# Routed experts of a mixture layer: weights as the stationary operand, tokens as the moving one, the last 42 hidden units packed

## Chip, cores and metric

One core of one Trainium2 chip runs the whole program in one launch; seven cores are idle. The metric is device time in microseconds of that core. The profiled execution is one more run of the same program, taken by the hardware profiler. Engines are named TensorE (PE in the profile, PEld for its loads of stationary tiles), VectorE (DVE), ScalarE (ACT), GpSimd (POOL) and SyncE (SP). All data are fp32.

## What is computed

One layer of a language model for 16 sequences of 256 tokens, 256 features wide: an adaptive embedding, an attention block with a triangular solve, and a mixture of experts. Only the last part is touched:

```python
gate = x @ Wg.T + routing_bias                 # x: layer-normed rows, (16, 256, 256); 8 experts
_, top_idx = top_k(gate, 4)
weights = softmax(gate over the chosen 4)      # 0 elsewhere
out = swiglu(x, Ws1, Ws2, Ws3)                 # the shared expert
h1, h2 = x @ W1[e].T, x @ W2[e].T              # 682 hidden units each
out += sum over e of weights[e] * ((sigmoid(h1) * h1 * h2) @ W3[e].T)
```

## The kernel before

The program runs five stages one after another; each is a block in which the five engines have instruction streams of their own and meet at semaphores. `Signal` counts rises of one semaphore; `wait(eng, n, signal, k)` holds engine `eng` until the k-th rise of round n (k = 0: all rises of the rounds before n).

*The router's stage* (`route_and_share`, a loop of 16 iterations of 256 tokens) norms the rows, writes them to `xn_scratch`, chooses four experts for each token, scatters token numbers and weights into a list by expert, and computes the shared expert. In each iteration SyncE also loads a sixteenth of the eight routed experts' weights with two DMAs (L1603 and L1604) into `W12` (gate and value weights, `[128, 8, 2, 2, 684]`) and `W3` (`[114, 8, 6, 256]`), where all of them stay for the last stage. They stand in SyncE's order between the load of the next rows, `h2s`, and the wait for the iteration's sum.

*The experts' stage* (`experts`) goes through 135 tiles of 128 tokens, sorted by expert; `tile` and `expert` are tables that a register load reads (`value_load`). For tile n:

- VectorE copies the token numbers into `gidx` (`tokens_in`), GpSimd gathers the rows into `xs` by an indirect DMA (L1943), TensorE transposes them (`rows_T`, two into `pX`), and ScalarE copies them to `xT` once `up_v` of the tile before has risen, since `xT` has one buffer.
- TensorE computes the gate half, `up(n, e, 0, pH, up_h)`: `xT` is stationary (128 features by 128 tokens), 341 weight columns move, two pieces times two chunks of features. ScalarE takes the silu. The value half, into `pV`, is the same, and VectorE multiplies both to `g` (`hidden_of`): tokens on the partitions, 682 units in the free dimension.
- TensorE transposes `g` in six tiles of 114 units (`hidden_T`, into `pT`); ScalarE and VectorE copy them to `hT` (`features`); TensorE multiplies, `hT` stationary and 256 columns of `W3` moving (`down_of`, into `pD`).
- VectorE scales by the routing weight to `y` (`weighed`), GpSimd adds `y` into `sum_scratch` by an indirect DMA (L1951), waits for its landing and raises `added`. `tokens_out(n)` on VectorE (copies `sidx` and `wcol`) waits for `added` of tile n - 1.

The order of TensorE's work is written out in `step(n, last)`; with `last` the tile before it is: up h of n, `hidden_T` of n - 1, `rows_T` of n + 1, up v of n, `down_of` of n - 1.

## Time and profile before

| | us |
|---|---|
| median of 3 runs | 3016.67 (2998.12 to 3017.98) |
| the profiled execution | 3006.48 |
| its span in the trace, first to last instruction | 3004.8 |
| mean granted clock of TensorE over the span | 0.907 |
| the experts' stage, by the timeline | about 1880 to 2990 |

A slice of the profile is read against the span, which is 1.7 us shorter than the profiled execution's time. The profiled execution lies 10.2 us under the median. A granted clock of 1.00 is 2.4 GHz.

### The profile page before, as it was taken

How to read it: one execution, taken by the hardware profiler on the slowest of the kernel's cores; microseconds unless marked ns; L12 is line 12 of the kernel's file. 1: busy time of each engine (PE TensorE's matmuls, PEld its weight loads, DVE VectorE, ACT ScalarE, POOL GpSimd, SP SyncE). 2: the span in 40 equal slices, each digit the busy share in tenths (PEclk: the TensorE clock that was granted, in tenths of full speed). 3: DMA queues.
4: the chain of work that ended last, by engine and by line, in shares of the span. 5: the costliest groups of instructions: out<-in, count | busy, mean ns of one | idle time of the engine just before them, and what ended most of it. 6: DMA issues, size and time to landing. Idle time of an engine off the chain costs nothing. (4 is left out here: it accounts for less than half of the span.)

```text
span 3004.8 us, 83561 instructions
## 1 busy us (share of the span) xinstructions
PE 2572.1 (86%) x28894; PEld 2024.5 (67%) x28895; DVE 1362.8 (45%) x3798; ACT 1005.2 (33%) x2181; POOL 1203.6 (40%) x1219
## 2 busy tenths in 40 slices
PE   4877782488888898888869897999999999999996
PEld 3555552377777777777657776677777777777774
DVE  3555553475666576576534444222222222222221
ACT  3666560144344444344333332121221221221221
POOL 4444441644444454453424343333333333333332
PEclk9899885697889898898889998999999999999998
DMA  2333336354445455454543332111121121121123
GB/s 48 102 100 98 97 98 124 69 116 92 99 103 115 88 110 109 92 110 99 108 125 99 98 101 77 29 33 33 32 33 33 31 33 33 32 33 32 33 33 79
DMA packets 435402, 225.94 MB, mean 75 GB/s; under 512 B 284955, under 2 KB 417520, under 8 KB 433090
## 3 DMA queue, kind: packets, MB, share of 16 engines
q1 hardware_dynamic: 399618, 180.35, 24.1%
q0 software_dynamic: 35584, 42.43, 9.2%
q8 instruction: 185, 3.03, 0.4%
q14 instruction: 15, 0.12, 0.0%
HBM read 138.94 MB, written 87.95 MB: 76 GB/s over the span
## 5 line engine op out<-in xcount | busy, mean ns | idle before, releaser
L1999 PE MATMUL pD<-W,hT 114*128 x1620 | 374.3, 381 | 6.3 <-DVE hT L2055 6.3
L1999 PEld LDWEIGHTS pD<-W,hT 114*128 114x128 f32 x1620 | 309.0, 191 | 68.6 <-issue 6.6
L1982 PE MATMUL pH<-W,xT 128*128 x1080 | 333.5, 451 | 1.3 <-ACT xT L2082 1.3
L1982 PE MATMUL pV<-W,xT 128*128 x1080 | 332.0, 450 | 0.0
L2087 ACT ACTIVATE sl<-pH 128x682 f32<-128x682 f32 x135 | 99.8, 739 | 616.5 <-PE pH L1982 616.5
L1429 ACT ACTIVATE Ps<-pS,nm 128x224 f32<-128x224 f32 (+7 forms) x512 | 166.6, 377 | 406.3 <-DVE nm L1281 406.3
L1982 PEld LDWEIGHTS pH<-W,xT 128*128 128x128 f32 x1080 | 205.1, 190 | 89.0 <-issue 3.3
L1160 PE MATMUL pS<-KS,Qh 64*64 64x32 f32 (+7 forms) x2048 | 213.1, 317 | 41.1 <-issue 40.8
L1982 PEld LDWEIGHTS pV<-W,xT 128*128 128x128 f32 x1080 | 194.3, 190 | 78.6
L1951 POOL DMA_INDIRECT sum_scratch<-y,sidx x135 | 215.0, 1593 | 70.5 <-issue 70.5
L2055 DVE COPY hT<-pT 114x256 f32<-114x256 f32 x135 | 57.3, 424 | 342.7 <-PE pT L1991 342.7
L2050 DVE TENSOR_TENSOR g<-sl,pV 128x682 f32<-128x682 f32 x135 | 116.9, 866 | 201.6 <-PE pV L1982 201.6
L1160 PEld LDWEIGHTS pS<-KS,Qh 64*64 64x64 f32 x2048 | 132.6, 146 | 77.6 <-issue 72.9
L1942 POOL TENSOR_TENSOR step<-zero 128x1 f32<-128x1 f32 x137 | 26.7, 195 | 389.2 <-DMA sum_scratch<-y,sidx 375.3
L1281 DVE TENSOR_REDUCE nm<-pS 128x2 f32<-128x64 f32 (+7 forms) x256 | 115.7, 452 | 125.8 <-PE pS L1171 124.4
L1668 PE MATMUL pU<-xT,W12s 128*114 128x256 f32 x768 | 171.9, 384 | 0.0
L237 POOL DMA_INDIRECT E<-in_emb,idx x152 | 145.9, 960 | 53.7 <-issue 53.6
L1943 POOL DMA_INDIRECT xs<-xn_scratch,gidx x137 | 136.6, 997 | 69.6 <-issue 68.6
L1162 PE MATMUL pK<-KS,Hb 64*64 64x128 f32 (+6 forms) x1792 | 160.6, 299 | 1.1 <-issue 1.0
L1186 PE MATMUL pT<-ident,Ps 128*128 128x128 f32 (+3 forms) x776 | 140.7, 311 | 22.6 <-issue 20.7
L1092 PE MATMUL pO<-Fw,Fwb 64*64 64x32 f32 x2304 | 106.8, 258 | 58.5 <-DMA Fwb<-heads_scratch 52.3
L1668 PEld LDWEIGHTS pU<-xT,W12s 128*114 128x114 f32 x768 | 137.1, 180 | 28.7
(275 smaller groups left out, 5390.9 us busy)
## 6 DMA issues: line engine op xcount, KB each, us to landing
heads_scratch<-FT SPq DMA_DIRECT2D x16, 1536.0 KB, 5.1
Fs<-heads_scratch SPq DMA_DIRECT2D x36, 512.0 KB, 5.2
W<-in_w SPq DMA_DIRECT2D x16, 684.0 KB
Fw<-heads_scratch SPq DMA_DIRECT2D x19, 512.0 KB, 5.1
Qb<-heads_scratch SPq DMA_DIRECT2D x72, 128.0 KB, 4.8
Wb<-heads_scratch SPq DMA_DIRECT2D x72, 128.0 KB, 4.5
xt_scratch<-NPs SPq DMA_DIRECT2D x72, 128.0 KB, 2.9
lane_M<-xt_scratch SPq DMA_DIRECT2D x18, 512.0 KB, 5.5
```

Of the source, the lines that this page charges most:

```text
L237: pool.indirect_dma_start(out=E[:, a, EO[i]:EO[i] + EW[i]], out_offset=None, in_=emb[i], in_offset=bass.IndirectOffsetOnAxis(ap=idx[:, a, ...
L1160: mm(pS[pair(1 - i), b, g % 2, 0:w], Qh[pair(i), e % 2, g, :, :], KS[pair(i), e % 2, g, 0:w], start=(g % 2 == 0), stop=False)
L1162: mm(pK[pair(i), b, g % 2, 0:w], Hb[pair(i), e % 2, g, :, :], KS[pair(i), e % 2, g, 0:w], start=(g % 2 == 0), stop=False)
L1186: last = pe.transpose(pT[0:w, g, :], Ps[:, e % 2, g, P * second:P * second + w], ident3[:])
L1281: dve.tensor_reduce(out=nm[:, e % 2, 2 * b:2 * b + 2], in_=pS[:, b, :, 0:CH * (c + 1)], axis=X, op=ALU.max, negate=True).then_inc(peak[b]. ...
L1429: last = act.activation(Ps[:, e % 2, g, 0:CH * (c + 1)], pS[:, b, g % 2, 0:CH * (c + 1)], ACT.Exp, bias=nm[:, e % 2, g:g + 1])
L1668: last = mm(pU[0:HT, t % 4, m, :], W12s[:, c, m, t * HT:(t + 1) * HT], xT[:, c, :], start=(c == 0), stop=(c == KC - 1))
L1943: pool.indirect_dma_start(out=xs[:], out_offset=None, in_=xn_d, in_offset=bass.IndirectOffsetOnAxis(ap=gidx[:], axis=0)).then_inc(gathered ...
L1951: pool.indirect_dma_start(out=acc_d, out_offset=bass.IndirectOffsetOnAxis(ap=sidx[:], axis=0), in_=y[:], in_offset=None, compute_op=ALU.ad ...
L1982: last = mm(bank[:, i, 0:HH], xT[:, c, :], W12[:, DS(e, 1), c, m, i * HH:(i + 1) * HH].rearrange("p o n -> p (o n)"), start=(c == 0), stop ...
L1999: last = mm(pD[:, 0:D], hT[:, t, :], W3[:, DS(e, 1), t, :].rearrange("p o n -> p (o n)"), start=(t == 0), stop=(t == NHT - 1))
L2050: dve.tensor_tensor(g[:, 0:HF].rearrange("p (i n) -> p i n", i=2), sl[:], pV[:, :, 0:HH], ALU.mult).then_inc(hidden.sem, 1)
```

## The change

In the experts' stage the weights become the stationary operand and `xT` the moving one. The 682 hidden units of each half are cut into five full tiles of 128 and a rest of 42. Units come out on the partitions, so that `g` is already laid out for the product that follows, in which tiles of `g` are stationary and 128-column halves of `W3` move (`pD` gets two banks, one for each half of the 256 output columns). The rests of both halves share one stationary tile, gate at columns 0 to 41 and value at 64 to 105, with zeros between; their product is `pR`, the silu goes to partitions 64 to 105, and the product of the two is written twice, to partitions 0 and 64 of `gr`, for two matmuls with 42 rows each at row offsets 0 and 64.

The stationary tiles of a matmul are addressed from `Wh`, `Wv` and `Wr`, into which VectorE copies the current expert's weights anew for each tile (2 x 768, 2 x 640 and 128 columns of 128 partitions). `hidden_T`, `features`, `pT` and `hT` are gone, and TensorE's step becomes: up h, up rest, down of n - 1, `rows_T` of n + 1, up v. VectorE's loop gets a new order. In the router's stage the weights are laid out in tiles of 128 units, with ten DMAs in each iteration, and GpSimd clears the zero columns ahead of the loop.

```diff
+NW = HF // P
+HR = HF - NW * P
+W_LOADS = 20
...
-            up_share, down_share = NE * KC // B, NE * NHT // B
-            w12_parts, w3_parts = w12.rearrange("p e (c n) -> p (e c) n", c=KC), w3.rearrange("p e (t n) -> p (e t) n", t=NHT)
-            W12_parts, W3_parts = W12[:].rearrange("p e c m n -> p (e c) (m n)"), W3[:].rearrange("p e t n -> p (e t) n")
-            with sp.Fori(0, B) as it:
-                wait(sp, it, normed, NA)
-                sp.dma_start(rows_of(xn_d, it), xn[:]).then_inc(xn_out.sem, 16)
-                sp.dma_start(h2s[:], rows_of(h2_d, (it + 1) % B)).then_inc(h2_in.sem, 16)
-                sp.dma_start(W12_parts[:, DS(it * up_share, up_share)], w12_parts[:, DS(it * up_share + KC, up_share)]).then_inc(w_in.sem, 16)
-                sp.dma_start(W3_parts[:, DS(it * down_share, down_share)], w3_parts[:, DS(it * down_share + NHT, down_share)]).then_inc(w_in.sem, 16)
-                wait(sp, it, summed, 1)
-                sp.dma_start(hres[:], rows_of(h2_d, (it + 1) % B)).then_inc(res_in.sem, 16)
-                sp.dma_start(rows_of(acc_d, it), acc[:]).then_inc(stored.sem, 16)
+            w12_parts = w12.rearrange("p e (c m n) -> p e c m n", c=KC, m=2)
+            w3_parts = w3.rearrange("p e (t n) -> p e t n", t=NHT)
...
+            pieces = []
+            for j in range(NW):
+                at = P * j
+                while at < P * (j + 1):
+                    rows = min(HT - at % HT, P * (j + 1) - at)
+                    pieces.append((j, at - P * j, at // HT, at % HT, rows))
+                    at += rows
+            def load_part(e, c):
+                for m in range(2):
+                    for to, of, units in ((m * (NW + 1) * P, 0, NW * P), (NW * P + 64 * m, NW * P, HR)):
+                        sp.dma_start(W12[:, DS(e, 1), c, to:to + units].rearrange("p o n -> p (o n)"),
+                                     w12_parts[:, DS(e + 1, 1), c, m, of:of + units].rearrange("p o n -> p (o n)")).then_inc(w_in.sem, 16)
+                for j, p0, i, r0, rows in pieces[5 * c:5 * (c + 1)]:
+                    sp.dma_start(W3[p0:p0 + rows, DS(e, 1), j, :].rearrange("p o n -> p (o n)"),
+                                 w3_parts[r0:r0 + rows, DS(e + 1, 1), i, :].rearrange("p o n -> p (o n)")).then_inc(w_in.sem, 16)
+                r0 = NW * P - (NHT - 1) * HT
+                sp.dma_start(W3r[64 * c:64 * c + HR, DS(e, 1), :].rearrange("p o n -> p (o n)"),
+                             w3_parts[r0:r0 + HR, DS(e + 1, 1), NHT - 1, P * c:P * (c + 1)].rearrange("p o n -> p (o n)")).then_inc(w_in.sem, 16)
+            sp.wait_ge(rest_zero.sem, rest_zero.count(2))
+            with sp.Fori(0, NE) as e:
+                for c in range(KC):
+                    it = e * KC + c
+                    wait(sp, it, normed, NA)
+                    sp.dma_start(rows_of(xn_d, it), xn[:]).then_inc(xn_out.sem, 16)
+                    sp.dma_start(h2s[:], rows_of(h2_d, (it + 1) % B)).then_inc(h2_in.sem, 16)
+                    load_part(e, c)
+                    wait(sp, it, summed, 1)
+                    sp.dma_start(hres[:], rows_of(h2_d, (it + 1) % B)).then_inc(res_in.sem, 16)
+                    sp.dma_start(rows_of(acc_d, it), acc[:]).then_inc(stored.sem, 16)
             sp.wait_ge(cleared.sem, cleared.count(48))
             sp.wait_ge(xn_out.sem, xn_out.count(16 * B))
...
+            pool.memset(W12[:, :, :, NW * P:(NW + 1) * P], 0.0).then_inc(rest_zero.sem, 1)
+            pool.memset(W3r[:], 0.0).then_inc(rest_zero.sem, 1)
             pool.wait_ge(cleared.sem, cleared.count(48))
...
-        sl = sb("sl5", [P, 2, HH])
-        g = sb("g5", [P, NHT * HT])
-        hT = sb("hT5", [HT, NHT, P])
...
+        Wh, Wv = sb("Wh5", [P, KC, (NW + 1) * P]), sb("Wv5", [P, KC, NW * P])
+        Wr = sb("Wr5", [P, P])
+        sl = sb("sl5", [P, NW * P])
+        slr = sb("slr5", [P, P])
+        g = sb("g5", [P, NW * P])
+        gr = sb("gr5", [P, P])
...
-        pH = ps("pH5", [P, 2, 512])
-        pV = ps("pV5", [P, 2, 512])
-        pT = ps("pT5", [P, 2, 512])
...
+        pH, pV = [ps(name, [P, 2, 512])[:].rearrange("p b n -> p (b n)")[:, 0:NW * P] for name in ("pH5", "pV5")]
+        pR = ps("pR5", [P, 512])[:, 0:P]
         pX = ps("pX5", [P, 512])
-        pD = ps("pD5", [P, 512])
+        pD = ps("pD5", [P, 2, 512])
...
-            def up(n, e, m, bank, signal):
-                for i in range(2):
+            def up(W, dst, signal):
+                for j in range(NW):
                     for c in range(KC):
-                        last = mm(bank[:, i, 0:HH], xT[:, c, :], W12[:, DS(e, 1), c, m, i * HH:(i + 1) * HH].rearrange("p o n -> p (o n)"),
-                                  start=(c == 0), stop=(c == KC - 1))
+                        last = mm(dst[:, j * P:(j + 1) * P], W[:, c, j * P:(j + 1) * P], xT[:, c, :], start=(c == 0), stop=(c == KC - 1))
                 last.then_inc(signal.sem, 1)
-            def hidden_T(n):
+            def up_rest():
+                for c in range(KC):
+                    last = mm(pR, Wh[:, c, NW * P:(NW + 1) * P], xT[:, c, :], start=(c == 0), stop=(c == KC - 1))
+                last.then_inc(up_r.sem, 1)
+            def down_of(n, e):
                 wait(pe, n, hidden, 1)
-                wait(pe, n, ht_a, 0)
-                wait(pe, n, ht_v, 0)
-                for t in range(NHT):
-                    last = pe.transpose(pT[0:HT, t // 4, t % 4 * P:(t % 4 + 1) * P], g[:, t * HT:(t + 1) * HT], ident5[:])
-                last.then_inc(ht_p.sem, 1)
-            def down_of(n, e):
-                wait(pe, n, ht_a, 1)
-                wait(pe, n, ht_v, 1)
+                wait(pe, n, hidden_r, 2)
+                wait(pe, n, w_r, 1)
                 wait(pe, n, scaled, 0)
-                for t in range(NHT):
-                    last = mm(pD[:, 0:D], hT[:, t, :], W3[:, DS(e, 1), t, :].rearrange("p o n -> p (o n)"), start=(t == 0), stop=(t == NHT - 1))
+                for j in range(NW):
+                    for x in range(2):
+                        mm(pD[:, x, 0:P], g[:, j * P:(j + 1) * P], W3[:, DS(e, 1), j, x * P:(x + 1) * P].rearrange("p o n -> p (o n)"), start=(j == 0), stop=False)
+                for x in range(2):
+                    r = slice(64 * x, 64 * x + HR)
+                    last = mm(pD[:, x, 0:P], gr[r, :], Wr[r, :], start=False, stop=True)
                 last.then_inc(down.sem, 1)
             def expert_of(n):
                 return pe.value_load(expert[0:1, DS(n, 1)], min_val=0, max_val=NE - 1)
             def step(n, last):
-                e = expert_of(n)
                 wait(pe, n, xt, 1)
+                wait(pe, n, w_h, 1)
                 wait(pe, n, silu, 0)
-                up(n, e, 0, pH, up_h)
+                up(Wh, pH, up_h)
+                wait(pe, n, hidden_r, 0)
+                up_rest()
                 if last is not None:
-                    e_last = expert_of(last)
-                    hidden_T(last)
+                    down_of(last, expert_of(last))
                 rows_T(n + 1)
-                up(n, e, 1, pV, up_v)
-                if last is not None:
-                    down_of(last, e_last)
+                wait(pe, n, w_v, 1)
+                wait(pe, n, hidden, 0)
+                up(Wv, pV, up_v)
             rows_T(0)
             step(0, None)
             with pe.Fori(0, NTILES - 1) as it:
                 step(it + 1, it)
-            hidden_T(NTILES - 1)
             down_of(NTILES - 1, expert_of(NTILES - 1))
...
+            def expert_of(n):
+                return dve.value_load(expert[0:1, DS(n, 1)], min_val=0, max_val=NE - 1)
+            def weights_h(n, e):
+                wait(dve, n, up_r, 0)
+                dve.tensor_copy(Wh[:], W12[:, DS(e, 1), :, 0:(NW + 1) * P].rearrange("p o c n -> p (o c) n")).then_inc(w_h.sem, 1)
+            def weights_v(n, e):
+                wait(dve, n, up_v, 0)
+                dve.tensor_copy(Wv[:], W12[:, DS(e, 1), :, (NW + 1) * P:].rearrange("p o c n -> p (o c) n")).then_inc(w_v.sem, 1)
+            def weights_r(n, e):
+                wait(dve, n, down, 0)
+                dve.tensor_copy(Wr[:], W3r[:, DS(e, 1), :].rearrange("p o n -> p (o n)")).then_inc(w_r.sem, 1)
+            def rest_of(n):
+                wait(dve, n, silu_r, 1)
+                wait(dve, n, down, 0)
+                for x in range(2):
+                    dve.tensor_tensor(gr[64 * x:64 * x + HR, :], slr[64:64 + HR, :], pR[64:64 + HR, :], ALU.mult).then_inc(hidden_r.sem, 1)
             def hidden_of(n):
                 wait(dve, n, up_v, 1)
                 wait(dve, n, silu, 1)
-                wait(dve, n, ht_p, 0)
-                dve.tensor_tensor(g[:, 0:HF].rearrange("p (i n) -> p i n", i=2), sl[:], pV[:, :, 0:HH], ALU.mult).then_inc(hidden.sem, 1)
-            def features(n):
-                wait(dve, n, ht_p, 1)
-                wait(dve, n, down, 0)
-                dve.tensor_copy(hT[:, 4:NHT, :], pT[0:HT, 1, 0:(NHT - 4) * P].rearrange("p (t n) -> p t n", n=P)).then_inc(ht_v.sem, 1)
+                dve.tensor_tensor(g[:], sl[:], pV, ALU.mult).then_inc(hidden.sem, 1)
             def weighed(n):
                 wait(dve, n, down, 1)
                 wait(dve, n, w_col, 1)
                 wait(dve, n, added, 0)
-                dve.tensor_scalar(y[:], pD[:, 0:D], wcol[:, 0:1], None, ALU.mult).then_inc(scaled.sem, 1)
+                dve.tensor_scalar(y[:].rearrange("p (x n) -> p x n", x=2), pD[:, :, 0:P], wcol[:, 0:1], None, ALU.mult).then_inc(scaled.sem, 1)
             tokens_in(0)
             tokens_in(1)
             tokens_in(2)
+            dve.wait_ge(w_in.sem, w_in.count(16 * W_LOADS * NE))
+            e, e_next = expert_of(0), expert_of(1)
+            weights_h(0, e)
+            weights_v(0, e)
+            weights_h(1, e_next)
+            weights_r(0, e)
+            rest_of(0)
             hidden_of(0)
             with dve.Fori(0, NTILES - 1) as it:
-                features(it)
+                e, e_next = expert_of(it + 1), expert_of(it + 2)
+                weights_v(it + 1, e)
                 tokens_in(it + 3)
+                tokens_out(it)
+                weights_h(it + 2, e_next)
+                weighed(it)
+                weights_r(it + 1, e)
+                rest_of(it + 1)
                 hidden_of(it + 1)
-                tokens_out(it)
-                weighed(it)
             tokens_out(NTILES - 1)
-            features(NTILES - 1)
             weighed(NTILES - 1)
...
@@ -2084,22 +2144,21 @@
             def silu_of(n):
                 wait(act, n, up_h, 1)
                 wait(act, n, hidden, 0)
-                act.activation(sl[:], pH[:, :, 0:HH], ACT.Silu).then_inc(silu.sem, 1)
-            def features(n):
-                wait(act, n, ht_p, 1)
-                wait(act, n, down, 0)
-                act.activation(hT[:, 0:4, :].rearrange("p t n -> p (t n)"), pT[0:HT, 0, :], ACT.Copy).then_inc(ht_a.sem, 1)
+                act.activation(sl[:], pH, ACT.Silu).then_inc(silu.sem, 1)
+            def silu_rest(n):
+                wait(act, n, up_r, 1)
+                wait(act, n, hidden_r, 0)
+                act.activation(slr[64:64 + HR, :], pR[0:HR, :], ACT.Silu).then_inc(silu_r.sem, 1)
             rows_T(0)
             silu_of(0)
+            silu_rest(0)
             rows_T(1)
             with act.Fori(0, NTILES - 1) as it:
                 silu_of(it + 1)
-                features(it)
+                silu_rest(it + 1)
                 rows_T(it + 2)
...
-        W12 = sb("W12", [P, NE, KC, 2, NHT * HT])
-        W3 = sb("W3", [HT, NE, NHT, D])
...
+        W12 = sb("W12", [P, NE, KC, (2 * NW + 1) * P])
+        W3 = sb("W3", [P, NE, NW, D])
+        W3r = sb("W3r", [P, NE, P])
```

## Rows read from the trace of the kernel before

**Rows 1.** The page, part 1: busy us of each engine and its instructions.

```profile
PE 2572.1 (86%) x28894; PEld 2024.5 (67%) x28895; DVE 1362.8 (45%) x3798; ACT 1005.2 (33%) x2181; POOL 1203.6 (40%) x1219
```

**Rows 2.** Window's us; busy us (x) of PE, PEld, DVE, ACT, POOL; granted clock; DMA; GB/s.

```profile
2300.00:2400.00 100.00, 100.00 (x448) 76.25 (x447) 27.89 (x75) 20.00 (x37) 37.00 (x50) 1.00 0.19 32
```

**Rows 3.** The chain of waits, one period of the expert stage: start us, us, what.

```profile
2488.87 2.30 PE pH L1982 x8
2491.17 0.66 PE pT L1991 x6
2491.82 0.22 PE pX L1976 x2
2492.04 2.29 PE pV L1982 x8
2494.34 2.59 PE pD L1999 x12
```

**Rows 4.** Timeline of one tile: start us, us, engine, line, what, [idle before, releaser].

```profile
2499.94 2.46 PE L1982 MATMUL pV<-W,xT 128*128 x8
...
2502.23 2.75 PE L1999 MATMUL pD<-W,hT 114*128 x12
...
2503.55 1.00 POOL L1943 DMA_INDIRECT xs<-xn_scratch,gidx  x1 [0.49 <-issue]
...
2505.03 0.48 DVE L2061 TENSOR_SCALAR y<-pD,wcol 128x256 f32<-128x256 f32 x1 [1.21 <-PE pD L1999]
...
2506.51 1.59 POOL L1951 DMA_INDIRECT sum_scratch<-y,sidx  x1 [0.51 <-issue]
...
2510.98 0.19 POOL L1942 TENSOR_TENSOR step<-zero 128x1 f32<-128x1 f32 x1 [2.87 <-DMA sum_scratch<-y,sidx]
```

**Rows 5.** TensorE's timeline, router stage: narrow matmuls with full stationary tiles, first and last.

```profile
1660.23 0.37 PE L1677 MATMUL pP<-topmask,ones 128*128 128x8 f32 x2
...
1660.90 0.37 PE L1680 MATMUL pP<-topmask,ones 128*128 128x8 f32 x2
```

**Rows 6.** TensorE's timeline, second tile of the expert stage, none before it to bring down.

```profile
1889.24 2.46 PE L1982 MATMUL pV<-W,xT 128*128 x8
1892.41 2.56 PE L1982 MATMUL pH<-W,xT 128*128 x8 [0.71 <-ACT xT L2082]
```

**Rows 7.** TensorE's timeline, first stage: full-height passes, 32-row passes, full-height passes.

```profile
305.53 0.88 PE L552 MATMUL pE<-ident,Em 128*128 128x128 f32 x6 [1.07 <-DVE Em L302]
306.33 1.13 PE L583 MATMUL pX<-xAT,wB_s 32*128 32x256 f32 x4
307.39 4.54 PE L560 MATMUL pE<-projT_s,ET 128*128 128x256 f32 x12
```

**Rows 8.** One line of VectorE, SBUF to SBUF: durations in ns, min/median/max.

```profile
L347 DVE TENSOR_SCALAR cv<-wpad,conv_s x34: 342/816/890, 47.1 to 436.5; 128x256 f32<-128x256 f32 x34
```

**Rows 9.** Timeline, first tile of the expert stage.

```profile
1885.19 3.99 PE L1982 MATMUL pH<-W,xT 128*128 x8 [0.56 <-ACT xT L2082]
...
1888.96 0.15 DVE L2036 CAST gidx<-slots 128x1 int32 x1 [4.31 <-DMA xs<-xn_scratch,gidx]
```

**Rows 10.** Timeline, the last product of the expert stage.

```profile
2984.36 0.48 DVE L2061 TENSOR_SCALAR y<-pD,wcol 128x256 f32<-128x256 f32 x1 [5.33 <-PE pD L1999]
```

**Rows 11.** Timeline, one iteration of the router stage: SyncE's weight loads, TensorE's wait.

```profile
1650.28 0.37 SPq L1603 DMA_DIRECT2D W<-in_w  x1
...
1650.97 0.31 SPq L1604 DMA_DIRECT2D W<-in_w  x1
...
1659.60 0.66 PE L1649 MATMUL pX<-ident,xn 128*128 128x128 f32 x4 [1.94 <-DVE xn L1711]
```

**Rows 12.** Timeline, end of the router stage: VectorE and a DMA issue of GpSimd.

```profile
1866.52 0.97 POOL L1636 DMA_INDIRECT slot_scratch<-pair,addr  x1 [0.30 <-issue]
...
1869.12 1.29 DVE L1832 TENSOR_TENSOR past<-nth,end 1x1096 f32<-1x1096 f32 x1
1869.31 1.94 POOL L1636 DMA_INDIRECT slot_scratch<-pair,addr  x1 [0.30 <-issue]
```

More of the change, by code:

```diff
@@ L1869, in route_and_share, with experts @@
     return [(moved, B), (carried, B + 1), (xt_p, B + 1), (xt, B + 1), (silu, NHT * B), (hidden, NHT * B), (up, NHT * B), (down, B)]
-def experts(nc, sems, loaded, consts, before, empty, W12, W3, w_in, tile, expert, xn_d, acc_d, slot_d, out):
-    HH = HF // 2
+def experts(nc, sems, loaded, consts, before, empty, W12, W3, W3r, w_in, tile, expert, xn_d, acc_d, slot_d, out):
     with ExitStack() as ctx:
@@ L2027, in _ @@
             dve.wait_ge(loaded.sem, loaded.count(16 * 2))
[L2028 removed]
+            dve.wait_ge(consts.sem, consts.count(3))
             def tile_of(n):
@@ L2118, in mixture @@
         before = route_and_share(nc, sems, loaded, consts, h2_rows, t["w12"], t["w3"], t["wg"], t["bias"], t["token_ids"], t["firsts"], t["pads"],
[L2119 to L2120 removed]
+                                 (t["tiles"], t["nth"], t["upto"], t["firsts"].unsqueeze(0)), W12, W3, W3r, w_in, carry, tile, expert, xn_d, acc_d, slot_d)
+        experts(nc, sems, loaded.onward(16 * 9), consts.onward(8), before, t["pads"][:, 0:2], W12, W3, W3r, w_in, tile, expert, xn_d, acc_d, slot_d, out)
 def kernel(**inputs):
```

20 lines of the change are left out of this document (8 added, 12 removed).

## Prediction

> **What bounds the kernel now.** I read the page's list of engines first: TensorE is busy 2572.1 of 3004.8 us, VectorE 1362.8, GpSimd 1203.6 [rows 1]. The change touches the stage of the routed experts and, ahead of it, the weight loads of the router's stage. In the expert stage a window of 100 us has TensorE busy for all of it at a granted clock of 1.00 (2.4 GHz) [rows 2]; the seven other windows between 2100 and 2900 us are alike. The chain of waits says what the period is made of: up pH 2.30, transposes pT 0.66 and pX 0.22, up pV 2.29, down pD 2.59, in sum 8.06 us for each of 135 tiles, with no other engine in it [rows 3]. So here everything that TensorE gains or loses counts whole, and the timeline shows what else has to fit in between [rows 4]: GpSimd gathers (0.49 + 1.00), waits for y, issues its add 1.0 us after y's end (5.03 + 0.48 to 6.51), spends 1.59 on it and is released 2.88 later (8.10 to 10.98). VectorE has 2.2 us of work in a period (27.9 per 100 us [rows 2]).
>
> **The passes.** One fp32 matmul is two passes (8 pH records for 4 matmuls), and each pass loads its stationary tile anew. What a pass costs: 2.30 / 8 = 0.287 us at 341 moving columns, 2.59 / 12 = 0.216 at 256, a transpose 0.66 / 6 = 0.109 at 128 [rows 3]. That is 0.83 ns a column plus 2 or 3 ns. With 8 moving columns and a 128-column stationary tile a pass doesn't fall below (0.90 - 0.23) / 6 = 0.112 us [rows 5], so the load alone sets that floor. At 128 moving columns both limits meet: 0.109 to 0.112. I take 0.112, as nothing says that a load is slowed by a stream beside it (at 256 columns it is wholly hidden). Removed per tile are 8 + 8 + 12 passes and six transposes: 2.30 + 2.29 + 2.59 + 0.66 = 7.84 us. Added are gate half 20 passes, rest 4, value half 20, down 20 + 4: 68 passes at 0.112 = 7.6 us. The pX pair stays. So dropping the transposes wins 0.66 us, and splitting into narrow passes gives 0.4 back: **-0.24 us a tile**, -0.4 at 0.109. "Standing" weights are no saving by themselves: every tile loads them all again.
>
> **The restart.** The order on TensorE changes from up h, transposes, rows_T, up v, down to up h, rest, down, rows_T, up v. ScalarE's copy pX to xT waits for up_v of the same tile, since xT has one buffer, and the next up h waits for that copy. Before, 2.59 us of down stood between up v and up h and hid it. Now nothing does, in each tile. The trace has this case once at full clock, in the stage's second tile, which has no down ahead of it: pV starts at 1889.24 and pH at 1892.41, with idle time ended by ACT xT; that is 3.17 us against 2.29 from pV to pD in the steady state (2499.94 to 2502.23). The eight pH passes there also last 2.56 instead of 2.46, as the first waits for its own weights [rows 4, 6]. Cost: 3.17 - 2.29 + 0.10 = **+0.98 us a tile**. The bounds are 0.88 (the new first pass gets its weights sooner) and 1.1.
>
> **The packed 42.** Their two down matmuls use rows 0 to 41 and 64 to 105, so the array goes from full height to half height and back. The nearest rows are in the first stage: six full transposes start at 305.53, four 32-row passes at 306.33, full-height ones at 307.39, all at the lengths of full clock [rows 7]. By the paces above these ten passes take 6 x 0.109 + 4 x 0.216 = 1.52 us; they take 1.86, so 0.34 for one switch there and back. Against that, a pass on the other row group can run beside its neighbour: of four passes one may vanish, -0.11. I take **+0.23 us**; the ends are -0.11 (no switch, overlap) and +0.40 (a full switch both ways, no overlap). The Trainium skill, in "TensorEngine Tiling (Array Packing)", Key Properties, says that changing the tiling mode drains TensorE; by that rule the switch costs in both directions, and by its neighbouring rule that tiles work independently the overlap is real. The trace agrees with the first, at 0.34 us for the pair.
>
> **Sum for the steady part.** 8.06 - 0.24 + 0.98 + 0.23 = 9.03; with the paces unrounded (68 x 0.1117 = 7.60) it is 9.0, **+0.94 us a tile**. 134 tiles follow the first: **+126 us**.
>
> **Work beside it, costed at nothing.** VectorE gains three copies. A one-scalar operation on 256 columns takes 342 ns at its quickest from SBUF [rows 8] and 0.48 us from PSUM (y) [rows 4]; the 0.14 between is half of 256 columns at 1.04 ns, so SBUF to SBUF goes two columns a step. With 0.15 of start the copies take 0.96 (2 x 768), 0.82 (2 x 640) and 0.22 us; at one column a step they would be 1.75, 1.5 and 0.28. With g (0.15 + 640 x 1.04 ns = 0.82), y 0.48, three small ones of 0.15 and two of 0.28 for the rest, VectorE has 4.3 us (5.8) of 9.0. What is queued behind its waits: weights_h stands behind tokens_out, which waits for the last add. That ring is y to add 1.0 + add 1.59 + landing 2.88 + small copies and a register load 0.8 + weights_h 0.96 + y 0.48 = 7.7 us, 1.3 under 9.0; the next up h needs w_h some 2.4 us after it comes. hidden(n) is ready 0.9 us into a step and down wants it at 3.7. weights_v has over 5 us. GpSimd's own ring, gather 1.7 + add 2.3 + landing 2.9 = 6.9, fits too. ScalarE's added silu of 42 rows lies under down. If a cover goes, its excess over 9.0 is paid 134 times.
>
> **The stage's start.** VectorE copies no weights before it has placed three gathers, the last at 1888.96; two register loads (0.5 each, estimated from GpSimd's 0.49) and 0.96 of copy put up h at about 1891.2, instead of 1885.19 [rows 9]. Then one step of 20 + 4 passes, partly at 1.2 GHz, rows_T and up v: about +7 us up to tile 1. **The end.** Tile 1's pH at 1892.41 plus 134 periods of 8.06 gives 2972.4 [rows 6]; the last y starts at 2984.36, 12 us later, as VectorE stands at tokens_out behind the last add before it can copy hT [rows 10]. After the change down needs only hidden, and y follows the add's landing: about 6 (the landing comes some 5 us into the step, as on GpSimd's ring, and then the small copies). So -6; the two cancel.
>
> **The router's stage.** Per iteration two weight DMAs become ten. SyncE needs 0.7 us for each (1650.28 to the next at 1650.97), so 7 us, to about 1657.3. What it waits for next is the iteration's sum, and that comes after a down which is still behind the pX of 1659.60; so the 7 us are hidden, and cost what exceeds some 10 us if not. hres and the store of acc are behind them but not due earlier. TensorE's wait there, 1.94 us an iteration, ends at xn, which hangs on h2in, issued ahead of the loads [rows 11]. If smaller loads disturb it more or less, that is up to 1 us x 16 either way; I take 0. GpSimd's two memsets come before the loop and before SyncE reaches it.
>
> **Result.** The profiled execution took 3006.5 us (span 3004.8), 10 below the median of 3016.7 and inside 2998 to 3018. 3006.5 + 126 + 1 = **3133 us**, 4% slower.
>
> **Rivals.**
> (a) The port between VectorE and GpSimd binds. For: the cv operation takes 342 ns at its quickest and 816 in the median [rows 8], and a GpSimd DMA issue that overlaps VectorE's past took 1.94 instead of 0.97 [rows 12]. The copies' 2.0 us would make GpSimd's ring 6.9 + 2.0 = 8.9, still under 9.0, and one issue held up by 0.97 VectorE's 7.7 + 1.0 = 8.7. With weights_h at one column a step as well it is 9.5: +0.5 x 134, about 3200. The Trainium skill, "SBUF — State Buffer", SBUF: two separate sides, calls this pair of ports an exclusive lock, and says fp32 copies inside SBUF starve GpSimd's descriptors; the 1.94 agrees with it.
> (b) Load and stream of a 128-by-128 pass don't overlap fully. They are never seen together at these sizes outside transposes. A third of overlap lost is +0.04 x 68 = 2.7 us a tile: 3490. Against: the floor of 0.112 doesn't move.
> (c) The other side: the saved transposes win. Without exposed copy and with the overlap a step is 8.06 - 0.24 - 0.11 = 7.7: -47 us, 2960. It decides at a restart plus switch below 0.24 us; but the copy has to lie between up v and up h, and where it did, TensorE idled 0.71 us ahead of 1892.41 [rows 6]. It needs xT to be free sooner than the code allows.
> (d) In between: restart and switch together cost only about as much as the passes give, 3006 +- 30.
>
> **Chances.** Forecast with its bounds 0.67 (step 8.5 to 9.3: 3066 to 3175), (a) 0.15, (b) 0.06, (c) 0.04, (d) 0.08. A step of 8.5 is 0.109 passes and -0.11 for the packing, 59 us above 3007, so the low end is 3066; the high end takes in (a) at 3205. About 1% is what a measurement of this kernel tells from no change. Faster 0.04, same 0.06, slower 0.90.
>
> **What would show it.** In the changed trace: the chain with 68 narrow passes of 0.109 to 0.112 us at clock 1.00; pH preceded by 0.7 us idle, ended by ACT xT; the first pass of the packed pair and the pX after it about 0.15 to 0.2 late; Wh copies of 0.96 and Wv of 0.82; GpSimd waiting for VectorE's signals or for pX, not the reverse. It is wrong if pH is preceded by no idle time, if the wait there ends on DVE Wh, if the clock falls in the new gaps, or if pass pace is above 0.12.

## The result, and the profile after

The changed kernel takes **3133.9 us** in the median of 4 runs (3118.7 to 3150.6), the kernel before 3007.4 (4 runs, 2994.7 to 3018.0): a ratio of **1.0434, interval 1.0385 to 1.0484**, so slower. The profiled execution of the changed kernel took 3118.7 us (span 3115.8), 112.2 more than the one of before.

Where the 112 us are, by three stretches that SyncE's queue cuts off (its first load of the router's stage, its load of the slots ahead of the experts, the end of the span):

| stretch | before | after | difference |
|---|---|---|---|
| up to the router's stage (nothing in it is changed) | 1505.0 | 1495.6 | -9.4 |
| router's stage | 371.1 | 378.4 | +7.3 |
| experts' stage | 1128.7 | 1241.8 | **+113.1** |
| outside the span | 1.7 | 2.9 | +1.2 |

And the experts' stage, by the starts of up h: first row numbers to tile 1's up h 12.53 and 20.35 us (+7.8); from tile 1 to tile 134, 133 periods of 8.057 and 8.902 us (+112.4); from the last up h to the end 40.8 and 33.5 us (-7.3).

The page of the changed kernel, part 1, answers to [rows 1]. TensorE has 16 us more work, the span has 111 more:

```profile
PE 2587.7 (83%) x33484; PEld 2246.2 (72%) x33485; DVE 1638.5 (53%) x4339; ACT 967.4 (31%) x2181; POOL 1208.1 (39%) x1220
```

The same window as [rows 2]: TensorE was busy for 100.00 us of 100 and is now for 92.23, at the same granted clock of 1.00. VectorE's 27.89 became 48.00, and it is still half idle.

```profile
2300.00:2400.00 100.00, 92.23 (x791) 87.54 (x791) 48.00 (x112) 15.44 (x34) 33.10 (x44) 1.00 0.18 29
```

The chain of waits, one period, answers to [rows 3]. There the chain stayed on TensorE; here it leaves it after pV, goes through ScalarE's copy of the rows, and comes back:

```profile
2485.89 2.49 PE pH L2016 x20
2488.39 0.45 PE pR L2021 x4
2488.83 2.23 PE pD L2031 x20
2491.07 0.42 PE pD L2034 x4
2491.49 0.37 PE pX L2010 x2
2491.86 2.25 PE pV L2016 x20
2494.10 0.02 issue
2494.12 0.02 ACTq L71
2494.14 0.04 issue
2494.18 0.39 ACT xT L2142
2494.58 0.22 issue
2494.79 2.49 PE pH L2016 x20
```

The timeline of a tile, answers to [rows 4, 6]. The copy xT is released by pV and ends TensorE's wait of 0.70 us; VectorE's copies (Wv, Wh, Wr) and GpSimd's two DMA issues lie beside, the issues at the lengths of before, 0.99 and 1.59:

```profile
2500.59 2.40 PE L2016 MATMUL pV<-xT,Wv 128*128 128x128 f32 x20
2500.84 0.22 DVE L2094 COPY Wr<-W3r 128x128 f32 x1
...
2501.60 0.99 POOL L1977 DMA_INDIRECT xs<-xn_scratch,gidx  x1 [0.49 <-issue]
...
2502.98 1.59 POOL L1985 DMA_INDIRECT sum_scratch<-y,sidx  x1 [0.17 <-issue]
2503.09 0.38 ACT L2142 ACTIVATE xT<-pX 128x256 f32<-128x256 f32 x1 [4.69 <-PE pV L2016]
...
2503.70 2.49 PE L2016 MATMUL pH<-xT,Wh 128*128 128x128 f32 x20 [0.70 <-ACT xT L2142]
2504.98 0.83 DVE L2090 COPY Wv<-W 128x1280 f32 x1 [1.04 <-issue]
...
2507.66 0.15 DVE L2077 CAST sidx<-slots 128x1 int32 x1 [1.43 <-POOLq L1988]
...
2507.95 0.96 DVE L2086 COPY Wh<-W 128x1536 f32 x1
```

### The profile page after: what moved, and what is told of

It reads as the page before. It is cut to its first block and busy times, and to the rows that moved or that the text cites. A ratio compares the mean times of both kernels' runs of the same rounds, so it can differ in the third digit from the quotient of the medians.

```text
span 3115.8 us, 94187 instructions
## 1 busy us (share of the span) xinstructions
PE 2587.7 (83%) x33484; PEld 2246.2 (72%) x33485; DVE 1638.5 (53%) x4339; ACT 967.4 (31%) x2181; POOL 1208.1 (39%) x1220
## 5 line engine op out<-in xcount | busy, mean ns | idle before, releaser
L2016 PE MATMUL pH<-xT,Wh 128*128 128x128 f32 x2700 | 338.7, 281 | 101.4 <-ACT xT L2142 94.6
L2016 PEld LDWEIGHTS pH<-xT,Wh 128*128 128x128 f32 x2700 | 313.6, 193 | 126.6 <-issue 126.6
L2031 PE MATMUL pD<-W,g 128*128 x2700 | 323.6, 275 | 1.1 <-DVE g L2105 1.1
L2016 PE MATMUL pV<-xT,Wv 128*128 128x128 f32 x2700 | 323.6, 275 | 0.0
L2031 PEld LDWEIGHTS pD<-W,g 128*128 128x128 f32 x2700 | 312.3, 192 | 1.3 <-issue 1.3
L2016 PEld LDWEIGHTS pV<-xT,Wv 128*128 128x128 f32 x2700 | 312.2, 192 | 0.0
L2142 ACT ACTIVATE xT<-pX 128x256 f32<-128x256 f32 x136 | 52.1, 383 | 657.4 <-PE pV L2016 630.6
L2147 ACT ACTIVATE sl<-pH 128x640 f32<-128x640 f32 x135 | 95.1, 704 | 390.8 <-PE pH L2016 390.8
L2105 DVE TENSOR_TENSOR g<-sl,pV 128x640 f32<-128x640 f32 x135 | 110.9, 821 | 187.7 <-PE pV L2016 187.7
L2090 DVE COPY Wv<-W 128x1280 f32 x135 | 112.2, 831 | 140.4 <-issue 140.4
```

The lines of the kernel that those rows point to most:

```text
L2016: last = mm(dst[:, j * P:(j + 1) * P], W[:, c, j * P:(j + 1) * P], xT[:, c, :], start=(c == 0), stop=(c == KC - 1))
L2031: mm(pD[:, x, 0:P], g[:, j * P:(j + 1) * P], W3[:, DS(e, 1), j, x * P:(x + 1) * P].rearrange("p o n -> p (o n)"), start=(j == 0), stop=False)
L2090: dve.tensor_copy(Wv[:], W12[:, DS(e, 1), :, (NW + 1) * P:].rearrange("p o c n -> p (o c) n")).then_inc(w_v.sem, 1)
L2142: act.activation(xT[:].rearrange("p c n -> p (c n)"), pX[:, 0:D], ACT.Copy).then_inc(xt.sem, 1)
```

## The experiments

Each is read by its period first, then by the length of the experts' stage, and only then by the total time, since the stages ahead of the experts scatter (the experts' stage starts anywhere between 1872 and 1920 us in these profiles). The period is the mean over 133 tiles, the stage runs from the slots' load to the end of the span. The ratio is to the kernel before on the same chip.

| kernel | period us | experts' stage us | median us | ratio to before |
|---|---|---|---|---|
| before, first and second profile | 8.057, 8.057 | 1128.7, 1130.6 | 3007 to 3027 | 1 |
| changed | 8.902 | 1241.8 | 3133.9 | 1.0434 (1.0385 to 1.0484) |
| r_restart | 7.937 | 1111.1 | 3010.0 | 0.9979 (0.9943 to 1.0015) |
| r_full | 8.778 | 1225.5 | 3128.2 | 1.0340 (1.0263 to 1.0418) |
| r_fullwide | 8.703 | 1214.5 | 3125.8 (one run) | |
| r_all | 7.741 | 1085.3 | 2988.0 | **0.9876** (0.9802 to 0.9950) |
| r_n64 | 8.849 | 1234.2 | 3156.6 (one run) | |
| r_order | 7.998 | 1125.4 | 3020.7 | 0.9976 (0.9952 to 0.9999) |
| r_order_all | 7.779 | 1096.1 | 2995.5 | **0.9886** (0.9839 to 0.9933) |
| r_copies | 8.902 | 1241.0 | 3141.7 | 1.0412 (1.0333 to 1.0490) |
| r_all_ring | 8.292 | 1160.8 | 3073.3 (one run) | |
| r_loads | 8.902 | 1240.8 | 3140.5 (one run) | |

**r_restart: two buffers for the turned rows.** ScalarE's copy for tile n now waits for up v of tile n - 2, the last reader of its buffer.

```
-        xT = sb("xT5", [P, KC, P])
+        xT = sb("xT5", [P, 2, KC, P])
...
-            with pe.Fori(0, NTILES - 1) as it:
-                step(it + 1, it)
+            with pe.Fori(0, (NTILES - 1) // 2) as it:
+                step(it * 2 + 1, it * 2, 1)
+                step(it * 2 + 2, it * 2 + 1, 0)
...
-                wait(act, n, up_v, 0)
+                if free is not None:
+                    wait(act, free, up_v, 0)
...
+                rows_T(it * 2 + 2, 0, it * 2 + 1)
```

> The turned rows (xT) get two buffers, so that ScalarE copies the next tile's rows while TensorE still reads this tile's in the second half of up; nothing else changes. My theory (the restart: up v can no longer start, nor end, before the copy of the next rows, so each step pays 0.97 us between the last pass of up v and the first of the next up h): the period of a tile falls from 8.90 to 7.93 us, the 134 steps give 130 us, and the time is about 3005 us (2995 to 3015), which is also the time of the kernel before. Rival (a ring of VectorE or GpSimd stands right behind: the copies of the weights, the row numbers and the add of the last tile): the period falls only to that ring, 8.2 to 8.6 us, and the time is 3040 to 3095 us. Rival (the restart is only where a slower ring's wait shows): no change, 3134 us. The pass itself stays at 0.112 us.

The stage lost 130.7 us, and the median of 3010.0 lies in the range that was expected. The chain no longer leaves TensorE. Its pieces keep their lengths, except that pH's piece falls from 2.49 to 2.23: it now starts where up v's last pass hands over, and its first pass is no longer late.

```profile
2487.51 2.23 PE pH L2016 x20
2489.74 0.45 PE pR L2021 x4
2490.19 2.23 PE pD L2031 x20
2492.42 0.42 PE pD L2034 x4
2492.85 0.37 PE pX L2010 x2
2493.22 2.23 PE pV L2016 x20
2495.45 2.23 PE pH L2016 x20
```

So it is the restart that made the change slower: without it, the new form of the products is 0.12 us a tile quicker than the old one and, by the whole kernel's time, not told apart from it. Both rivals fall: the period dropped by the whole 0.965 us, so no other ring of waits is longer than 7.94 us.

**r_full: the last 42 units without packing.**

```
-        gr = sb("gr5", [P, P])
+        gr = sb("gr5", [P, 2, P])
+            pool.memset(gr[:], 0.0).then_inc(consts.sem, 1)
...
-                    r = slice(64 * x, 64 * x + HR)
-                    last = mm(pD[:, x, 0:P], gr[r, :], Wr[r, :], start=False, stop=True)
+                    last = mm(pD[:, x, 0:P], gr[:, x, :], Wr[:], start=False, stop=True)
```

> Only the last 42 hidden units of down change: the two 42-row products that sit in two row groups of the array become two full-height products against tiles filled up with zeros; four passes as before, no change of the array's mode. Theory (the mode switch costs more than running side by side gains): the two boundaries cost 0.13 us a tile by the trace, so the period falls from 8.90 to 8.77 us and the time by 17 us to about 3116 us (ratio 0.9945). By the value I forecast with, 0.23 us, it would be -31 us. Rival (the packing pays or is neutral, the 0.13 us belongs to the wait for the tokens' rows or to reading down's PSUM): no change or up to 15 us slower, since two passes of 0.112 us no longer overlap.

The stage lost 16.3 us, the period 0.124. In the whole kernel's time 16 us are not told from scatter, and the median of 3128.2 misses the expected 3116. The chain has 0.45 and 0.22 us where the packed form has 0.42 and 0.37:

```profile
2493.45 0.45 PE pD L2034 x4
2493.90 0.22 PE pX L2011 x2
```

But a piece of the chain runs to the modelled end of its last pass, so it can't say where inside the stretch the time goes. The starts of the passes can. TensorE's timeline from down's last full-height pass to the first pass of up v, in narrow windows, with packing:

```profile
2490.79 0.28 PE L2031 MATMUL pD<-W,g 128*128 x1
2490.99 0.38 PE L2034 MATMUL pD<-Wr,gr 42*128 42x128 f32 x2
2491.21 0.28 PE L2034 MATMUL pD<-Wr,gr 42*128 42x128 f32 x2
2491.42 0.44 PE L2010 MATMUL pX<-ident,xs 128*128 128x128 f32 x2
2491.69 0.28 PE L2016 MATMUL pV<-xT,Wv 128*128 128x128 f32 x1
```

and without:

```profile
2493.18 0.28 PE L2032 MATMUL pD<-W,g 128*128 x1
2493.29 0.61 PE L2034 MATMUL pD<-Wr,gr 128*128 128x128 f32 x4
2493.74 0.38 PE L2011 MATMUL pX<-ident,xs 128*128 128x128 f32 x2
2493.95 0.28 PE L2017 MATMUL pV<-xT,Wv 128*128 128x128 f32 x1
```

Without packing every start is 0.112 or 0.109 us behind the one before, and the stretch takes 0.777 us. With packing it takes 0.901 (0.900 to 0.904 in 130 tiles), although its four passes start two by two, 0.007 us apart. Each pair runs side by side, so two of the four passes vanish, which is worth 2 x 0.112 = 0.22 us. The switch to half height and back must then cost 0.124 + 0.224 = 0.35 us. About 0.19 of it lies on the way in: the first pair starts 0.205 us behind the last full-height pass, and the second 0.21 behind the first, where 0.112 is the pace. The other 0.15 lies on the way out: the first transpose starts 0.21 us behind the second pair, and the second one 0.165 behind the first instead of 0.109.

**r_fullwide: down with 256 moving columns besides.**

```
-                    for x in range(2):
-                        mm(pD[:, x, 0:P], g[:, j * P:(j + 1) * P], W3[:, DS(e, 1), j, x * P:(x + 1) * P].rearrange("p o n -> p (o n)"), start=(j == 0), stop=False)
+                    mm(pD[:, 0, 0:D], g[:, j * P:(j + 1) * P], W3[:, DS(e, 1), j, :].rearrange("p o n -> p (o n)"), start=(j == 0), stop=False)
```

> Full-height last products (as in the run that changed them alone, period 8.78 us) and down with five products of 256 moving columns in place of ten of 128, one PSUM bank. Theory (only the sum of the passes counts, 10 x 0.215 against 20 x 0.112 us): period 8.70 us, 0.2% less time than with the full-height products alone, about 3115 us, inside what runs scatter, so that the chain's down piece of 2.16 instead of 2.23 us is what tells. Rival (both halves of down in one bank, read by VectorE while the next down starts, cost a wait that two banks hid): a gap ahead of down and a period of 8.8 to 9.1 us.

The period fell by 0.075 us more, to the expected 8.70, the stage lost another 11.0 us, and no gap opened ahead of down. (The one run took 3125.8 us where about 3115 was expected, inside what runs scatter.)

```profile
2484.07 2.16 PE pD L2031 x10
2486.23 0.44 PE pD L2033 x4
2486.67 0.22 PE pX L2011 x2
```

**r_all: the three edits together.** Its diff is the three above.

> Three edits on the changed kernel at once: two buffers for the turned rows, the last 42 hidden units of down as two full-height products against zero-filled tiles (no packing of two row groups), and the ten products of down with 128 moving columns replaced by five with 256, in one PSUM bank. Theory: 0.97 us of restart, 0.13 us of the packed pair and 20 passes of 0.112 against 10 of 0.215 us (0.09 us) all lie on TensorE's path; the period falls from 8.90 to about 7.73 us and the time to 2977 us (2965 to 2995), 1% under the kernel before. Rival (VectorE's ring of 7.7 us, GpSimd's of 6.9, as I reckoned them for the forecast, are in fact longer, since the profile of the changed kernel shows the last add waited for by VectorE): it stops at 7.9 to 8.3 us, 3000 to 3050 us.

The three single savings, 130.7 + 16.3 + 11.0 = 158.0 us of the stage, came to 156.5 together, so they hardly share anything. This version beats the kernel before, by 1.2% (interval 0.5% to 2.0%). TensorE is busy for the whole window again:

```profile
2300.00:2400.00 100.00, 100.00 (x780) 96.70 (x779) 54.06 (x130) 17.65 (x39) 52.43 (x52) 1.00 0.21 33
```

**r_n64: half the moving columns in up v.**

```
-                        last = mm(dst[:, j * P:(j + 1) * P], W[:, c, j * P:(j + 1) * P], xT[:, c, :], start=(c == 0), stop=(c == KC - 1))
+                        last = mm(dst[:, j * P:j * P + cols], W[:, c, j * P:(j + 1) * P], xT[:, c, 0:cols], start=(c == 0), stop=(c == KC - 1))
...
-                up(Wv, pV, up_v)
+                up(Wv, pV, up_v, P // 2)
```

> Up's value half moves only 64 of the 128 tokens' columns past each standing block of weights (the value products of the other 64 tokens are left out; the number of passes and loads stays). My theory (a pass of 128 columns stands on the load of its 128x128 tile, 0.112 us, and the stream of 128 columns at 0.83 ns would be 0.107 by itself): the pass stays at 0.112 us, up v at 2.25 us, the period at 8.90 us, the time within 0.3% of the changed kernel, 3125 us. Rival (the stream sets the pass, the load is hidden beside it): a pass of 0.055 us, up v 1.1 us, the period 7.8 us, the time about 2985 us.

```profile
2488.58 2.19 PE pV L2016 x20
```

Half the columns took 2.19 us instead of 2.25 for the same 20 passes. The difference, 0.054 us by the starts, comes once in the twenty: the second pass starts 0.058 us behind the first, and all others keep the 0.112. So the stream doesn't set the pace of a pass. Nor does the issuing of an instruction, as the packed passes start 0.007 us apart. What is left is the load of the stationary tile. The expected time was missed, 3156.6 for 3125, but not in this stage: it lost 7.6 us, while the router's stage ran at a granted clock of 0.84 and took 403.7, and the stages ahead of it took 1516 us instead of 1496.

**r_order: one buffer, another order.**

```
                 up(Wh, pH, up_h)
+                wait(pe, n, w_v, 1)
+                wait(pe, n, hidden, 0)
+                up(Wv, pV, up_v)
                 wait(pe, n, hidden_r, 0)
                 up_rest()
+                rows_T(n + 1)
                 if last is not None:
                     down_of(last, expert_of(last))
-                rows_T(n + 1)
-                wait(pe, n, w_v, 1)
-                wait(pe, n, hidden, 0)
-                up(Wv, pV, up_v)
...
-                wait(act, n, up_v, 0)
+                wait(act, n, up_r, 0)
```

with VectorE's steps as weights_v, weights_h, tokens_in, hidden_of (which now waits for down), rest_of, tokens_out, weighed, weights_r.

> The changed kernel with one buffer for the turned rows as it is, and the orders on TensorE and VectorE changed instead: up h, up v, the packed rest of up, the transposes of the next tile's rows, and then the last tile's down. ScalarE's copy of the next rows then waits for the rest of up and runs while down streams 2.65 us. Theory (the 0.97 us of restart is the place of the copy in the order and no other cost of standing weights): period 7.93 to 7.95 us, time about 3005 us, the same as with two buffers. Rival (a new wait comes in: the copies of both halves of the weights, 0.82 and 0.96 us, must now both land between the end of up v and the next up h, 3.3 us, and VectorE's g for this tile must wait for down to leave its buffer): a gap of 0.3 to 0.8 us a tile, period 8.2 to 8.7 us, 3045 to 3110 us.

The period of 8.00 is 0.90 under the changed kernel's with the same tiles in memory: the loss belonged to the place of the copy. Both expected values were missed by a little, 7.93 to 7.95 us and 3005 us (3020.7; the kernel before took 3025.2 on this chip). A tile takes 7.982 us in the median, 0.045 over that with two buffers: up h now follows the packed pair, and its first pass is 0.10 us late where the transposes lost 0.056. Five tiles take 0.2 to 0.7 us more; why is not shown. In sum 133 x 0.061 = 8.1 us, a first tile 3.1 us longer and an end 3.1 us longer make up the 14.3 us by which the stage is over that of two buffers.

**r_order_all: this order with the two other edits.**

> The same order with the full-height last products and the five products of 256 moving columns. Theory: the savings add up as they did with two buffers, period 7.73 us, the stage 1085 us, the time about 2985 us, 1.2% under the kernel before, with no second buffer. Rival (down's one bank is read by VectorE for y while TensorE has only up between two downs, and VectorE has g and the rest ahead of y): y comes late for the add and the ring through the add sets 8.0 to 8.4 us, 3020 to 3075 us.

The expected 7.73 us holds in the median tile (7.737, as in r_all), but a few tiles take up to 1.25 us more, the mean is 7.779, and the expected 1085 and 2985 us were missed. The stage is 10.8 us over that of r_all and 33.6 under the mean of the two of before. It too beats the kernel before, by 1.1% (0.7% to 1.6%), without the second buffer.

**r_copies: a weight copy done twice.**

```
                 dve.tensor_copy(Wv[:], W12[:, DS(e, 1), :, (NW + 1) * P:].rearrange("p o c n -> p (o c) n")).then_inc(w_v.sem, 1)
+                dve.tensor_copy(Ws[:], W12[:, DS(e, 1), :, (NW + 1) * P:].rearrange("p o c n -> p (o c) n")).then_inc(spare.sem, 1)
```

> VectorE copies the value half of every expert's weights twice, the second time into a tile that nothing reads: 0.82 us more of VectorE's work, and of its shared port, in every tile. Theory (the copies lie beside TensorE's work; VectorE has more than 1.2 us of slack in a tile of 8.90 us): no change, within 0.3% of the changed kernel, period 8.90 us. Rival (the copies hold the port that GpSimd needs to build the descriptors of its two DMAs, or VectorE's ring sets the period): up to 0.8 us a tile, 107 us, so 3240 us; a third of it, 36 us, if only one of the two DMA issues is held up.

Nothing moved: the period is the same to 1 ns and the stage 0.8 us shorter. In this kernel 0.82 us of VectorE's work in each tile is free. This is a test of VectorE's slack and not of the port: the second copy lies behind both issues of GpSimd, and the gathers keep their 1.00 us.

**r_all_ring: the copy ahead of y done twice, in the three-edit kernel.**

```
                 dve.tensor_copy(Wh[:], W12[:, DS(e, 1), :, 0:(NW + 1) * P].rearrange("p o c n -> p (o c) n")).then_inc(w_h.sem, 1)
+                dve.tensor_copy(Ws[:], W12[:, DS(e, 1), :, 0:(NW + 1) * P].rearrange("p o c n -> p (o c) n")).then_inc(spare.sem, 1)
```

> The kernel with all three edits (period 7.73 us) with the weights of up h copied twice, the second time into a tile that nobody reads: 0.96 us more between VectorE's row numbers for the add and its y. This measures the ring through the add, y and the next add, which my forecast put at 7.7 us. If it is 7.7, the period becomes 8.66 us and the time about 3110 us. If it is what the rows of the three-edit kernel add up to (add's issue to y's end 6.3, y to the next add's issue about 0.6, so 6.9 us), the period becomes about 7.9 us and the time about 3010 us. If neither (rival: the copies never stand in a ring, only TensorE counts): no change, 7.73 us, 2988 us.

Now the chain goes over the add and VectorE, not over TensorE. The period rose by 0.55 us. The timeline, one turn of the ring:

```profile
2480.05 1.59 POOL L1988 DMA_INDIRECT sum_scratch<-y,sidx  x1 [0.51 <-issue]
2485.18 1.90 POOL L1980 DMA_INDIRECT xs<-xn_scratch,gidx  x1 [0.48 <-issue]
2487.65 0.19 POOL L1987 TENSOR_TENSOR step<-zero 128x1 f32<-128x1 f32 x1 [0.57 <-DVE y L2115]
2488.36 1.59 POOL L1988 DMA_INDIRECT sum_scratch<-y,sidx  x1 [0.52 <-issue]
```

```profile
2484.77 0.15 DVE L2079 CAST sidx<-slots 128x1 int32 x1 [3.20 <-POOLq L1991]
2484.92 0.15 DVE L2081 COPY wcol<-slots 128x1 f32 x1
2485.13 0.96 DVE L2089 COPY Wh<-W 128x1536 f32 x1
2486.01 0.95 DVE L2090 COPY Ws<-W 128x1536 f32 x1
2486.88 0.48 DVE L2115 TENSOR_SCALAR y<-pD,wcol 128x256 f32<-128x256 f32 x1
```

Issue 1.59, landing 3.13 (2481.64 to sidx at 2484.77), small copies 0.36, Wh 0.88 to the next start, Ws 0.87, y 0.48, y's end to the next issue 1.00: 8.31 us, and 7.4 without Ws. So neither value held: the ring is 7.4 us, 0.3 under what I forecast and 0.5 over what I read off the three-edit kernel. My reading had 0.6 us from y's end to the next add's issue, and the shortest in r_all is 1.00. r_all at 7.74 stands 0.3 us above the ring.

**r_loads: four weight DMAs an iteration instead of ten. b_again: the kernel before, once more.**

```
-                for m in range(2):
-                    for to, of, units in ((m * (NW + 1) * P, 0, NW * P), (NW * P + 64 * m, NW * P, HR)):
-                        sp.dma_start(W12[:, DS(e, 1), c, to:to + units].rearrange("p o n -> p (o n)"),
...
-                for j, p0, i, r0, rows in pieces[5 * c:5 * (c + 1)]:
...
+                sp.dma_start(W12[:, DS(e, 1), c, :].rearrange("p o n -> p (o n)"),
+                             w12[:, DS(e + 1, 1), at:at + wide].rearrange("p o n -> p (o n)")).then_inc(w_in.sem, 16)
+                j, n = (0, 3) if c == 0 else (3, 2)
+                for p0, rows in ((0, HT), (HT, P - HT)):
+                    sp.dma_start(W3[p0:p0 + rows, DS(e, 1), j:j + n, :].rearrange("p o j n -> p (o j n)"),
```

> The changed kernel with the routed weights brought in by four DMAs an iteration of the router's stage instead of ten, of the same number of bytes but in whole rows (the blocks land in the wrong places, so the experts' products are of shuffled weights; their number and shapes are the same). Theory (the ten small DMAs disturb the tokens' load that the next iteration hangs on; VectorE waits 37.6 us for it in the stage instead of 32.9): the wait falls back to about 33 us and the stage, at the same granted clock, shortens by 3 to 5 us; at 0.90 from 378 to 374 us. Rival (the stage's length only follows the granted clock, which differs from run to run: 371 us at 0.91, 378 at 0.90, 386 at 0.88, 395 at 0.86 in the profiles so far): the wait stays at 35 to 38 us and the stage lies on that line, 4 us for each 0.01 of clock. The expert stage's period stays at 8.90 us in both cases.

> The kernel before, unchanged, for a second profile. What I ask of it: how far the untouched stages and the router's stage scatter from run to run. Theory (the 9 us by which the untouched stages were shorter in the profile of the changed kernel are scatter of the clock): the experts' stage takes 1128 to 1130 us and a period of 8.06 us again, while the stages ahead of it differ by 5 to 30 us from the first profile and the router's stage follows the granted clock. Rival (the stages are repeatable and the changed kernel's differ for a reason of its own): the router's stage takes 371 us within 1 us and starts at 1505 us.

The router's stage as one window (after POOL's busy time and count stands the granted clock). Of the changed kernel, and then of r_loads and of b_again:

```profile
1495.56:1873.99 378.43, 319.93 (x1508) 267.67 (x1508) 171.19 (x741) 136.51 (x229) 132.72 (x154) 0.90 0.35 98
```

```profile
1508.16:1896.90 388.74, 330.52 (x1508) 275.75 (x1508) 171.43 (x741) 136.52 (x229) 132.16 (x154) 0.87 0.32 97
```

```profile
1492.21:1872.38 380.17, 324.30 (x1508) 271.54 (x1508) 170.00 (x741) 136.49 (x229) 130.12 (x152) 0.89 0.33 98
```

The stage follows the clock. With the ten loads it took 378.4 us at 0.90, 386.4 at 0.88, 388.4, 388.5 and 392.2 at 0.87, 395.5 and 395.2 at 0.86, 396.3 and 399.3 at 0.85, 403.7 at 0.84: 4.2 us for each 0.01, with some 2 us of scatter about that line. The kernel before took 371.1 at 0.91 and 380.2 at 0.89, 2 to 3 us under the line, and r_loads lies on it. That is less than the clock's last digit is worth, so a cost of 2 to 3 us for the ten loads is likely and not shown, and four DMAs don't give it back: VectorE waits for the tokens 32.9 and 33.6 us in the two profiles of before, 35.5 to 39.6 with ten loads, 36.2 with four. The first theory of r_loads fell. And the router's stage started at 1492 us in the second profile of before and at 1505 in the first, so the -9.4 us lies inside the scatter.

## Why the prediction came out

I forecast 3133 us and 90% for slower; the median is 3133.9. The agreement to 1 us is luck: the profiled execution is 14 us quicker than the sum forecast for it. Step by step:

- **The passes: held.** 68 passes at 0.112 us (2.23 for 20, 0.45 for 4). Taking the restart and the packing out of the measured +0.845 us leaves -0.244 for this term, and -0.24 was forecast.
- **The restart: held.** 0.98 forecast. From pV to pH 3.11 us against 2.23 of passes, and the first pH pass 0.09 late; r_restart takes away 0.965 us a tile. This is the step that decides the sign.
- **The packed 42: the term that was mis-sized.** "I take +0.23 us" was 0.34 for a switch there and back less 0.11, "of four passes one may vanish". It measured +0.124. The switch was sized right: 0.35. The overlap was not: both pairs ran side by side, so two passes vanished and gave back 0.22. With 134 tiles the 0.106 is 14 us, about the whole difference in the steady part, 126 us forecast and 112.4 measured.
- **The sum: 4 us off by itself.** Its terms, -0.24, +0.98 and +0.23, make 0.97 us a tile and 9.03 for the step. The unrounded paces that it names don't change this, yet it goes on with 9.0 and +0.94. By its own terms it is 130 us and not 126, so this slip made the forecast look 4 us closer than its terms were.
- **The work beside: held.** The copies last 0.96, 0.83 and 0.22 us as worked out. The ring that I put at 7.7 is 7.4 us, as landing, register load and small copies take 3.49 us where I had 3.68, and what follows a copy starts 0.08 before its length is over. Either value is under the period of 8.90.
- **Start +7, end -6:** +7.8 and -7.3, so they cancel as said.
- **The router's stage at 0:** perhaps 2 to 3 us, not told from scatter.
- **Rival (a), the port:** it did not decide, but it exists. In r_all 84 of the 117 gathers between 2000 and 2900 us have no copy of Wh or Wv beside them and take 0.99 to 1.07 us; the other 33 have 0.38 to 0.85 us of one beside them and take 1.24 to 1.73, 1.71 in the median. This is such a one:

```profile
2232.02 0.96 DVE L2086 COPY Wh<-W 128x1536 f32 x1
2232.14 1.71 POOL L1978 DMA_INDIRECT xs<-xn_scratch,gidx  x1 [0.49 <-issue]
```

  In the changed kernel the longer period keeps them apart (101 gathers, 0.99 to 1.01 us, none beside a copy of Wh or Wv; three of 101 adds do meet one and take 1.81 to 1.97 us instead of 1.59), so it was no test of the port. With the same order on VectorE 8 gathers of 114 meet a copy at a period of 7.94 us (r_restart) and 33 of 117 at 7.74 (r_all); with the other order none of 115 does at 7.78 (r_order_all). I had set out the rival as a slower engine; what counts is whether the two meet, and then whether GpSimd's issue is on the path. The Trainium skill, "SBUF — State Buffer", SBUF: two separate sides, says that such copies starve GpSimd's descriptors. By that rule an issue beside a copy is late, and the 1.71 agrees.
- **Rivals (b), (c) and (d):** (b) fell with the pace of 0.112. (c) named a step of 7.7 us and 2960 us with the copy hidden and the packing a gain of 0.11. r_restart is that kernel, with xT free sooner as (c) said it needed, and its step is 7.94, since the packing costs 0.124 instead. That r_all comes to 7.74 is no proof of (c): it gets there without packing and with wider products. (d) fell too: restart and switch came to 1.09 us together, against 0.24 from the passes.

**What stays open.** The medians lie above what the experts' stage explains. Taking the stage's difference to the mean of before (1129.7) from the difference between the medians of the kernel and of before in the same set of runs leaves 14 us for the changed kernel, 10 for r_full and r_all, 8 for r_copies, 6 for r_restart, 4 for r_order_all and 0 for r_order. The ten loads may account for 2 to 3 of it. The rest is of the size by which the medians scatter, and its cause stays open.

## What to carry to other kernels

When steps are reordered on the engine that bounds the kernel, look for the single-buffered tile whose last reader now sits directly ahead of its next user: each crossing engine costs its whole round trip (here 0.97 us, 134 times), and a second buffer or another order gives it back. Cost fp32 products by the pass, the dearer of its load (0.112 us for 128 by 128) and its stream (0.83 ns a column at a granted clock of 1.00), before counting on a form in which either operand "stands". And pack row groups only where the passes that vanish pay for the switch there and back: here 0.35 us against two passes of 0.112, so it would take four (an estimate from these two numbers). When two forms of one stretch are compared, take the starts of the passes in it and not the pieces of the chain.

## What the runs showed that I had not expected

- Two 42-row fp32 products in two row groups ran fully side by side (their passes start 0.007 us apart), and packing them still lost 0.124 us, as the switch costs about 0.19 us on the way in and 0.15 on the way out.
- Nearly the whole difference between runs of one kernel sits in the stages ahead of the experts; in the router's stage it goes with the granted clock (0.91 to 0.84 is 371 to 404 us); the experts' stage repeats to 2 us (1240.8, 1241.0, 1241.8 in three kernels that ought to agree). A change of 10 us can be read there and not in the total time.
